# The lower parts of the experts' products: on VectorE, one or two places behind each product, where they were on GpSimd

## The chip, the cores and the metric

One core of one Trainium2 chip runs the kernel. The metric is the device time of one execution in microseconds, as the median of several runs. Below, TensorE (PE), VectorE (DVE), ScalarE (ACT), GpSimd (POOL) and SyncE (SP) are the core's engines; each has a queue of its own, worked off in order, and they wait for each other by semaphores.

## What is computed

```python
def reference(x, tok_emb, codebook, proj_w, W_in, a_param, G, gate_w, up_w, down_w, lora_A, lora_B):
    h = where(text, tok_emb[x], codebook[x - 8000] @ proj_w.T)      # 2048 tokens, D = 512
    # gated linear recurrence on layernorm(h)
    gates = einsum('bse,fe->bsf', ln(h), W_in)
    a = exp(-8 * sigmoid(gates[..., 512:]) * softplus(a_param))
    b = sqrt(1 - a * a) * sigmoid(gates[..., :512]) * ln(h)
    h = h + associative_scan(a, b)
    # eight experts with 64 features each, top 2 of a softmax, and a LoRA branch
    y = ln(h)
    w = top-2 weights of softmax(y @ G)
    gated = silu(einsum('bsh,efh->bsef', y, gate_w)) * einsum('bsh,efh->bsef', y, up_w)
    out = einsum('bsef,bse,ehf->bsh', gated, w, down_w)
    out = out + einsum('bser,bse,ehr->bsh', einsum('bsh,erh->bser', y, lora_A), w, lora_B)
    return h + out
```

## The kernel before, in words

The 2048 tokens go in NB = 4 blocks of BT = 512. A block passes an embedding, a first normalisation, the gates (8 products of 512x512, two for each of four chunks of 128 channels), the recurrence over the tokens, a second normalisation and the experts. Every matmul is split into three: each operand is kept as a high part, rounded to fp32r, and a low part, the rest; the high-high, high-low and low-high products are added up (split_product, lines L281 to L283). So for every operand there are two steps: a copy that rounds (ScalarE) and a subtraction that leaves the low part.

The order of all work on each engine is written out by hand. Block b's experts run together with the recurrence of block b + 1: for blocks 0 and 1 this is one loop of two turns (Fori), block 2 and block 3 follow in straight code. Block 3 has no recurrence beside its experts.

In the experts of a block, TensorE makes for each chunk c = 0 to 3 (128 expert features, that is two experts) the gate product and the up product into four PSUM banks (ring 0 to 3), then the LoRA product. VectorE's silu_up(b, c) takes them: it multiplies the tanh that ScalarE has left in prod[c % 3] with the gate bank (this sets gate_used) and with the up bank (up_used). TensorE's spread gives every feature the weight of its expert, in a bank; weigh(b, n) multiplies prod with it. n is the place in ORDER = (0, 1, 2, LORA, 3). ScalarE's high_prod(b, n) copies the product to xg_hi (prod_hi_ready), and the low part, prod - xg_hi, goes to xg_lo (prod_lo_ready). At last the "down" products (down_part, tile "rows") read both parts chunk by chunk, in the order of ORDER, for four tiles j of 128 tokens; finish(b, j) adds them to hidden.

The banks are reused, so TensorE waits for VectorE inside a block: expert(b, 3, 1), the last up product, goes to bank 1, which silu_up(2) reads in its first step (gate_used of 3). The two tanh slots that come round again wait too: ScalarE's silu(b, 3) waits for prod_lo_ready of 1, the LoRA copy for that of 2. In the "down" product of the first tile TensorE waits for prod_lo_ready of n + 1 ahead of chunk n.

recur(b, c) on VectorE is a multiplication (L851) and a scan (L856) of 128x512, and after the last chunk a product of 128x4, the carry (L861). It waits for mix_ready, ScalarE's square roots. norm_1 and norm_2 are VectorE's normalisations of one tile, and mix_in adds the recurrence's result, turned back by TensorE, to hidden and takes its statistics; inverse_std on GpSimd makes the reciprocal deviations from them.

Of the kernel before, what the change touches and what calls it, by code (L numbers as in the profile page):

```python
# [27 lines left out]
F32 = mybir.dt.float32  # L28
F32R = mybir.dt.float32r
I32 = mybir.dt.int32  # L30
ALU = mybir.AluOpType
# [8 lines left out]
NB = T // BT  # L40
# [9 lines left out]
GC = KC + 1  # L50
LORA = KC
ORDER = (0, 1, 2, LORA, 3)
# [6 lines left out]
def tower_program(nc, ids, tok_emb, codebook, proj, w_in, a_param, router, w_ffn,  # L59
                  identity, selector, rank, out):  # L60
    ctx = ExitStack()
    with ctx:
        def sb(name, shape, dt=F32):
            return ctx.enter_context(nc.sbuf_tensor(name, shape, dt))

        def sem(name):
            return ctx.enter_context(nc.semaphore(name))
# [19 lines left out]
        xg_hi = sb("xg_hi", [P, GC, BT], F32R)  # L87
        xg_lo = sb("xg_lo", [P, GC, BT], F32R)
# [6 lines left out]
        prod = sb("prod", [P, 3, BT])  # L95
# [7 lines left out]
        moments1 = sb("moments1", [P, TT, 2])  # L103
        moments2 = sb("moments2", [P, TT, 2])
        rstd1 = sb("rstd1", [P, TT, 1])
# [64 lines left out]
        prod_hi_ready = sem("prod_hi_ready")  # L170
# [8 lines left out]
        stats1_done = sem("stats1_done")  # L179
# [22 lines left out]
        rstd1_ready = sem("rstd1_ready")  # L202
        rstd2_ready = sem("rstd2_ready")
        prod_lo_ready = sem("prod_lo_ready")
# [40 lines left out]
        def register_wait_ends(eng):  # L245


            eng.sem_inc(wait_carrier, 1)
# [516 lines left out]
        def _(dve):  # L765
# [76 lines left out]
            def clamp(b, c):  # L842

                dve.wait_ge(exp_done, 2 * (KC * b + c) + 1)
                dve.tensor_scalar(mix[:, c, :], mix[:, c, :], 1.0, None, ALU.min)\
                    .then_inc(clamped, 1)

            def recur(b, c):

                dve.wait_ge(mix_ready, KC * b + c + 1)  # L850
                dve.tensor_tensor(chan[:, c, :], chan[:, c, :], mix[:, c, :], ALU.mult)\  # L851
                    .then_inc(b_ready, 1)
                dve.wait_ge(b_ready, KC * b + c + 1)
                if c == 0:
                    dve.wait_ge(carried, b + 1)
                dve.tensor_tensor_scan(chan[:, c, :], decay[:, c, :], chan[:, c, :],  # L856
                                       initial=carry[:, c, :], op0=ALU.mult, op1=ALU.add)\
                    .then_inc(scanned, 1)
                if c == KC - 1:
                    dve.wait_ge(scanned, KC * (b + 1))  # L860
                    dve.tensor_tensor(carry[:, :, :], chan[:, :, BT - 1:BT],  # L861
                                      keep[:, b, :].unsqueeze(2), ALU.mult).then_inc(carried, 1)
# [64 lines left out]
            def silu_up(b, c):  # L927

                gate_bank, up_bank = ((1, 2), (3, 0), (1, 3), (2, 1))[c]
                slot = prod[:, c % 3, :]  # L930
                dve.wait_ge(silu_tanh, KC * b + c + 1)
                dve.scalar_tensor_tensor(slot, slot, 1.0, ring[gate_bank][:, :],
                                         ALU.add, ALU.mult).then_inc(gate_used, 1)
                dve.wait_ge(gate_used, KC * b + c + 1)
                dve.wait_ge(expert_done, 2 * KC * b + 2 * c + 2)
                dve.tensor_tensor(slot, slot, ring[up_bank][:, :], ALU.mult).then_inc(up_used, 1)

            def weigh(b, n):

                c = ORDER[n]  # L940
                slot = prod[:, c % 3, :]
                if c == LORA:
                    dve.wait_ge(lora_copied, b + 1)
                else:
                    dve.wait_ge(up_used, KC * b + c + 1)
                dve.wait_ge(spread_done, GC * b + n + 1)
                dve.tensor_tensor(slot, slot, ring[(2, 0, 3, 2, 1)[n]][:, :], ALU.mult)\  # L947
                    .then_inc(weighted, 1)

            def finish(b, j):  # L950
                dve.wait_ge(down_done, TT * b + j + 1)
                dve.tensor_tensor(hidden[:, TT * b + j, :], hidden[:, TT * b + j, :],  # L952
                                  rows[j % 2][:, :], ALU.add).then_inc(finished, 1)
# [154 lines left out]
            def experts(b, recur_next, embed_next):  # L1108
                route_steps(b, 1, 3)
                if recur_next:  # L1110
                    for c in range(KC):
                        clamp(b + 1, c)
                silu_up(b, 0)
                route_steps(b, 4, ROUTE)
                silu_up(b, 1)
                if embed_next:
                    embed(b + 2, 2)
                weigh(b, 0)
                if recur_next:
                    recur(b + 1, 0)  # L1120
                    recur(b + 1, 1)
                silu_up(b, 2)
                weigh(b, 1)
                if recur_next:
                    recur(b + 1, 2)
                silu_up(b, 3)
                weigh(b, 2)
                if recur_next:
                    recur(b + 1, 3)
                weigh(b, 3)  # L1130
                weigh(b, 4)

            with dve.Fori(0, NB - 2) as i:
                gates(i + 1, True)
# [35 lines left out]
        def _(pool):  # L1170
# [29 lines left out]
            def inverse_std(b, moments, rstd, stats_done, done, count, first=0, last=TT):  # L1200

                pool.wait_ge(stats_done, 2 * (TT * b + last))
                register_wait_ends(pool)
                pool.tensor_scalar(rstd[:, first:last, :], moments[:, first:last, 1:2], EPS, None,  # L1204
                                   ALU.add).then_inc(done, 1)
                pool.wait_ge(done, count + 1)
                pool.tensor_tensor(rstd[:, first:last, :], rstd[:, first:last, :],  # L1207
                                   minus_half[:, first:last, :], ALU.pow).then_inc(done, 1)
# [13 lines left out]
                for c in range(KC):  # L1222
                    whole_x(b, c)

            def experts(b, embed_next):
                if embed_next:
                    inverse_std(b + 2, moments1, rstd1, stats1_done, rstd1_ready, 2 * (b + 3))
                for n, c in enumerate(ORDER):
                    pool.wait_ge(prod_hi_ready, GC * b + n + 1)
                    pool.tensor_tensor(xg_lo[:, c, :], prod[:, c % 3, :],  # L1230
                                       xg_hi[:, c, :].bitcast(F32), ALU.subtract)\
                        .then_inc(prod_lo_ready, 1)

            def low_win(m):
                pool.wait_ge(win_hi_ready, m + 1)
                pool.tensor_tensor(win_part(win_lo, m), win_raw(m),
# [52 lines left out]
            with pool.Fori(0, NB - 2) as i:  # L1289
                split_latents(i + 2, i)  # L1290
                gates(i + 1)
                experts(i, True)
            gates(NB - 1)
            experts(NB - 2, False)
            inverse_std(NB - 1, moments2, rstd2, stats2_done, rstd2_ready, 2 * (NB - 1))
            experts(NB - 1, False)

# [47 lines left out]
```

## Time and profile before

| | us |
|---|---|
| median of 3 runs | 342.62 |
| lowest and highest | 342.08, 344.48 |
| profiled execution, its own time | 343.81 |
| profiled execution, span from first to last instruction | 342.0 |

The profile is of one execution. Its span is the time from the first to the last instruction, and 1.8 us of its time lie around it. All times of rows are counted from the span's start. In a timeline's row stand start, duration, engine, line, operation, what is written and read; "x2" is a row of two such operations one after the other. Durations of neighbours on VectorE overlap a little, so the distance of two starts is what an operation takes of the queue. A square bracket holds the idle time of the engine before the row and what ended it. The mean granted clock of TensorE is 0.984 of full speed.

### The profile page before, as it was taken

The page shows a single profiled execution, that of the slowest core. Times are in us where ns is not written, and L with a number is a line of the kernel's source. Part 1 is how long each engine was busy: PE and PEld are TensorE (multiplying, and loading weights), DVE is VectorE, ACT ScalarE, POOL GpSimd, SP SyncE. Part 2 cuts the span into 40 slices and gives each one's busy share as a digit, 9 for nine tenths or more (in the row PEclk, how much of TensorE's full clock was granted, in tenths as well). Part 3 has the DMA queues.
Part 4 walks back from the last instruction along what each step waited for, and adds up shares of the span by engine and source line. Part 5 has one row for each costly group of instructions (what it writes and reads, how often), then busy time and mean ns, then how long its engine had stood idle before and what let it go on. Part 6 is the DMA issues. An engine that isn't in the chain of part 4 may idle for free.

```text
span 342.0 us, 4315 instructions
## 1 busy us (share of the span) xinstructions
PE 304.8 (89%) x1446; PEld 247.0 (72%) x1446; DVE 228.7 (67%) x422; ACT 129.7 (38%) x201; POOL 125.3 (37%) x109
## 2 busy tenths in 40 slices
PE   0577974999799999999799999998899998999996
PEld 0356853877578877888578877886688876888884
DVE  5576889697878996306968996348626998344331
ACT  5133953671571822222471732123363621112210
POOL 7788879855700254000700353007000361001230
PEclk9999898799999999999999999999999999999999
DMA  4275510022000001100000001100000001200002
GB/s 112 82 267 169 211 63 1 7 78 79 0 3 0 0 2 52 70 0 0 0 0 0 0 0 61 63 1 0 0 3 0 0 2 46 77 3 0 0 31 92
DMA packets 6591, 13.47 MB, mean 39 GB/s; under 512 B 1738, under 2 KB 2073, under 8 KB 6576
## 3 DMA queue, kind: packets, MB, share of 16 engines
q1 hardware_dynamic: 4352, 10.05, 8.2%
q0 software_dynamic: 1792, 2.91, 3.0%
q10 hardware_dynamic: 432, 0.33, 0.3%
q8 instruction: 8, 0.13, 0.2%
q14 instruction: 7, 0.06, 0.1%
HBM read 10.90 MB, written 4.19 MB: 44 GB/s over the span
## 4 chain that ended last, share of the span: by engine, by line
PE 50%; DVE 19%; issue 14%; POOL 11%; DMA 1%; ACT 1%; POOLq 0%; DVEq 0%
PE ring L281 10%; PE ring L282 10%; PE ring L283 10%; POOL xg_lo L1230 5%; PE rows L281 4%; PE rows L283 4%; PE rows L282 4%; DVE chan L839 3%; PE turn L312 3%; DVE normed L798 3%; DVE chan L856 3%; POOL rstd L1207 2%; POOL hidden L1177 2%; PE turn L343 1%; DVE chan L851 1%
## 5 line engine op out<-in xcount | busy, mean ns | idle before, releaser
L1230 POOL TENSOR_TENSOR xg_lo<-prod,xg_hi 128x512 fp32r<-128x512 f32 x20 | 33.2, 1670 | 84.3 <-ACT xg_hi L652 84.3
L281 PE MATMUL ring<-x_hi,ffn_hi 128*128 128x512 f32 x144 | 56.9, 395 | 0.0
L283 PE MATMUL ring<-x_hi,ffn_lo 128*128 128x512 f32 x144 | 56.3, 391 | 0.0
L282 PE MATMUL ring<-x_lo,ffn_hi 128*128 128x512 f32 x144 | 56.1, 390 | 0.0
L281 PE MATMUL ring<-xg_hi,win_hi 128*128 128x512 f32 (+1 forms) x108 | 41.0, 380 | 0.0
L1204 POOL TENSOR_SCALAR rstd<-moments 128x4 f32<-128x4 f32 (+1 forms) x9 | 2.4, 262 | 104.2 <-DVE moments L775 104.1
L283 PE MATMUL ring<-xg_hi,win_lo 128*128 128x512 f32 (+1 forms) x108 | 39.6, 367 | 0.0
L282 PE MATMUL ring<-xg_lo,win_hi 128*128 128x512 f32 (+1 forms) x108 | 39.6, 366 | 0.0
L281 PE MATMUL rows<-ffn_hi,xg_hi 128*128 128x512 f32 x80 | 32.6, 407 | 1.5 <-POOL xg_lo L1230 1.5
L312 PE MATMUL turn<-ident,normed 128*128 128x128 f32 x120 | 18.9, 289 | 15.7 <-DVE normed L798 7.4
L798 DVE TENSOR_SCALAR normed<-hidden,moments,rstd 128x512 f32<-128x512 f32 (+1 forms) x32 | 26.2, 839 | 9.1 <-POOL rstd L1207 8.7
L282 PE MATMUL rows<-ffn_lo,xg_hi 128*128 128x512 f32 x80 | 31.3, 391 | 0.0
L283 PE MATMUL rows<-ffn_hi,xg_lo 128*128 128x512 f32 x80 | 31.3, 391 | 0.0
L283 PEld LDWEIGHTS ring<-x_hi,ffn_lo 128*128 128x128 f32 x144 | 27.0, 188 | 5.8
L281 PEld LDWEIGHTS ring<-x_hi,ffn_hi 128*128 128x128 f32 x144 | 27.1, 188 | 5.5
L282 PEld LDWEIGHTS ring<-x_lo,ffn_hi 128*128 128x128 f32 x144 | 27.1, 188 | 5.5
L312 PEld LDWEIGHTS turn<-ident,normed 128*128 128x128 f32 x120 | 13.8, 145 | 22.2 <-DVE normed L798 8.7
L952 DVE TENSOR_TENSOR hidden<-hidden,rows 128x512 f32 (+1 forms) x16 | 10.9, 687 | 26.2 <-PE rows L283 26.2
L652 ACT ACTIVATE xg_hi<-prod 128x512 fp32r<-128x512 f32 x20 | 12.5, 632 | 29.8 <-DVE prod L947 29.8
L1177 POOL DMA_INDIRECT latents<-codebook,image_idx x16 | 21.9, 1370 | 4.9 <-issue 4.2
L283 PEld LDWEIGHTS ring<-xg_hi,win_lo 128*128 128x128 f32 x108 | 20.3, 188 | 3.4
L281 PEld LDWEIGHTS ring<-xg_hi,win_hi 128*128 128x128 f32 x108 | 20.4, 189 | 3.2 <-DVE xg_lo L805 0.4
(149 smaller groups left out, 615.7 us busy)
## 6 DMA issues: line engine op xcount, KB each, us to landing
out<-hidden SPq DMA_DIRECT2D x16, 256.0 KB, 2.0
hidden<-w_ffn SPq DMA_DIRECT2D x4, 512.0 KB, 6.0
decay<-w_in SPq DMA_DIRECT2D x2, 512.0 KB, 4.8
mix<-w_in SPq DMA_DIRECT2D x2, 512.0 KB, 6.5
prod<-w_ffn SPq DMA_DIRECT2D x2, 512.0 KB, 3.7
chan<-w_ffn SPq DMA_DIRECT2D x1, 512.0 KB, 3.5
chan<-proj ACTq DMA_DIRECT2D x1, 256.0 KB
latents<-codebook,image_idx POOLq DMA_INDIRECT x16, 2.9
```

Of the source, the lines that this page charges most:

```text
L281: pe.matmul(acc, w_hi, x_hi, start=first, stop=False)
L282: pe.matmul(acc, w_hi, x_lo, start=False, stop=False)
L283: return pe.matmul(acc, w_lo, x_hi, start=False, stop=last)
L312: mm = pe.transpose(bank[:, c * P:(c + 1) * P], normed[:, j % 2, c * P:(c + 1) * P], ident[:, :])
L652: act.activation(xg_hi[:, c, :], prod[:, c % 3, :], ACT.Copy)\
L798: dve.tensor_scalar(normed[:, j % 2, :], hidden[:, TT * b + j, :], moments[:, j, 0:1], rstd[:, j, :], ALU.subtract, ALU.mult)\
L839: dve.scalar_tensor_tensor(chan[:, c, :], mix[:, c, :], 1.0, chan[:, c, :], ALU.add, ALU.mult).then_inc(gated, 1)
L856: dve.tensor_tensor_scan(chan[:, c, :], decay[:, c, :], chan[:, c, :], initial=carry[:, c, :], op0=ALU.mult, op1=ALU.add)\
L952: dve.tensor_tensor(hidden[:, TT * b + j, :], hidden[:, TT * b + j, :], rows[j % 2][:, :], ALU.add).then_inc(finished, 1)
L1177: pool.indirect_dma_start(out=dst(j), out_offset=None, in_=table, in_offset=bass.IndirectOffsetOnAxis(ap=idx[:, t:t + 1], axis=0), bounds_ ...
L1207: pool.tensor_tensor(rstd[:, first:last, :], rstd[:, first:last, :], minus_half[:, first:last, :], ALU.pow).then_inc(done, 1)
L1230: pool.tensor_tensor(xg_lo[:, c, :], prod[:, c % 3, :], xg_hi[:, c, :].bitcast(F32), ALU.subtract)\
```

## The change

GpSimd's experts function with its five subtractions per block goes. VectorE gets low_prod(b, n), the same subtraction with the same wait for prod_hi_ready and the same signal prod_lo_ready, at written-out places of its queue: place 0 behind recur(b + 1, 0), place 1 ahead of silu_up(b, 3), place 2 behind weigh(b, 3), places 3 and 4 behind weigh(b, 4). On GpSimd inverse_std stays where it was in the loop; in straight code the last inverse_std of block NB - 1 is no longer behind subtractions. Nothing changes on TensorE, ScalarE and SyncE.

```diff
--- before.py
+++ after.py
@@ -947,6 +947,13 @@
                 dve.tensor_tensor(slot, slot, ring[(2, 0, 3, 2, 1)[n]][:, :], ALU.mult)\
                     .then_inc(weighted, 1)
 
+            def low_prod(b, n):
+                c = ORDER[n]
+                dve.wait_ge(prod_hi_ready, GC * b + n + 1)
+                dve.tensor_tensor(xg_lo[:, c, :], prod[:, c % 3, :],
+                                  xg_hi[:, c, :].bitcast(F32), ALU.subtract)\
+                    .then_inc(prod_lo_ready, 1)
+
             def finish(b, j):
                 dve.wait_ge(down_done, TT * b + j + 1)
                 dve.tensor_tensor(hidden[:, TT * b + j, :], hidden[:, TT * b + j, :],
@@ -1118,17 +1125,23 @@
                 weigh(b, 0)
                 if recur_next:
                     recur(b + 1, 0)
+                low_prod(b, 0)
+                if recur_next:
                     recur(b + 1, 1)
                 silu_up(b, 2)
                 weigh(b, 1)
                 if recur_next:
                     recur(b + 1, 2)
+                low_prod(b, 1)
                 silu_up(b, 3)
                 weigh(b, 2)
                 if recur_next:
                     recur(b + 1, 3)
                 weigh(b, 3)
+                low_prod(b, 2)
                 weigh(b, 4)
+                low_prod(b, 3)
+                low_prod(b, 4)
 
             with dve.Fori(0, NB - 2) as i:
                 gates(i + 1, True)
@@ -1221,15 +1234,6 @@
                 inverse_std(b - 1, moments2, rstd2, stats2_done, rstd2_ready, 2 * (b - 1))
                 for c in range(KC):
                     whole_x(b, c)
-
-            def experts(b, embed_next):
-                if embed_next:
-                    inverse_std(b + 2, moments1, rstd1, stats1_done, rstd1_ready, 2 * (b + 3))
-                for n, c in enumerate(ORDER):
-                    pool.wait_ge(prod_hi_ready, GC * b + n + 1)
-                    pool.tensor_tensor(xg_lo[:, c, :], prod[:, c % 3, :],
-                                       xg_hi[:, c, :].bitcast(F32), ALU.subtract)\
-                        .then_inc(prod_lo_ready, 1)
 
             def low_win(m):
                 pool.wait_ge(win_hi_ready, m + 1)
@@ -1289,11 +1293,9 @@
             with pool.Fori(0, NB - 2) as i:
                 split_latents(i + 2, i)
                 gates(i + 1)
-                experts(i, True)
+                inverse_std(i + 2, moments1, rstd1, stats1_done, rstd1_ready, 2 * (i + 3))
             gates(NB - 1)
-            experts(NB - 2, False)
             inverse_std(NB - 1, moments2, rstd2, stats2_done, rstd2_ready, 2 * (NB - 1))
-            experts(NB - 1, False)
 
 
 
```

VectorE's queue in the loop, the experts' part from weigh(b, 0) to silu_up(b, 3), before (L851 and L856 are recur, L932 and L936 silu_up, L947 weigh; REGISTER_ALU rows belong to waits):

```order
L947 TENSOR_TENSOR prod<-prod,ring 128x512
L851 TENSOR_TENSOR chan<-chan,mix 128x512
L856 SCALAR_TENSOR_TENSOR chan<-decay,carry,chan 128x512
L851 TENSOR_TENSOR chan<-chan,mix 128x512
L856 SCALAR_TENSOR_TENSOR chan<-decay,carry,chan 128x512
L932 SCALAR_TENSOR_TENSOR prod<-prod,ring 128x512
```

The same place now:

```order
L947 TENSOR_TENSOR prod<-prod,ring 128x512
L851 TENSOR_TENSOR chan<-chan,mix 128x512
L856 SCALAR_TENSOR_TENSOR chan<-decay,carry,chan 128x512
L953 TENSOR_TENSOR xg_lo<-prod,xg_hi 128x512
L851 TENSOR_TENSOR chan<-chan,mix 128x512
L856 SCALAR_TENSOR_TENSOR chan<-decay,carry,chan 128x512
L932 SCALAR_TENSOR_TENSOR prod<-prod,ring 128x512
```

The subtraction L953 of place 0 stands between the recurrence's first and second chunk, and silu_up(b, 2) (L932) one row further down.

VectorE's queue at the end of block 2's experts, where mix_in of block 3 follows (L861 is the carry, L793 and L771 are mix_in), before:

```order
L856 SCALAR_TENSOR_TENSOR chan<-decay,carry,chan 128x512
L861 TENSOR_TENSOR carry<-chan,keep 128x4
L947 TENSOR_TENSOR prod<-prod,ring 128x512 x2
L793 TENSOR_TENSOR hidden<-hidden,turn 128x512 x2
L771 BN_STATS stats<-hidden 128x6 x2
```

The same place now:

```order
L856 SCALAR_TENSOR_TENSOR chan<-decay,carry,chan 128x512
L861 TENSOR_TENSOR carry<-chan,keep 128x4
L947 TENSOR_TENSOR prod<-prod,ring 128x512
L953 TENSOR_TENSOR xg_lo<-prod,xg_hi 128x512
L947 TENSOR_TENSOR prod<-prod,ring 128x512
L953 TENSOR_TENSOR xg_lo<-prod,xg_hi 128x512 x2
L793 TENSOR_TENSOR hidden<-hidden,turn 128x512 x2
```

Three subtractions stand ahead of mix_in (L793), one between the two weigh and two behind them.

## Rows read from the trace of the kernel before

**Rows 1.** The page's part 1: busy time, share, instructions of each engine.

```profile
PE 304.8 (89%) x1446; PEld 247.0 (72%) x1446; DVE 228.7 (67%) x422; ACT 129.7 (38%) x201; POOL 125.3 (37%) x109
```

**Rows 2.** The page's groups by line: busy, mean ns | idle before, releaser.

```profile
L1230 POOL TENSOR_TENSOR xg_lo<-prod,xg_hi 128x512 fp32r<-128x512 f32 x20 | 33.2, 1670 | 84.3 <-ACT xg_hi L652 84.3
```

**Rows 3.** Timeline of TensorE, first block: start us, us, instruction, idle time before.

```profile
116.97 0.40 PE L404 MATMUL ring<-xg_hi,select 128*128 128x512 f32 x1
...
119.93 0.39 PE L281 MATMUL ring<-x_hi,ffn_hi 128*128 128x512 f32 x1
...
127.92 0.50 PE L281 MATMUL rows<-ffn_hi,xg_hi 128*128 128x512 f32 x1 [0.27 <-POOL xg_lo L1230]
...
131.31 0.39 PE L283 MATMUL rows<-ffn_hi,xg_lo 128*128 128x512 f32 x1
...
132.16 0.50 PE L281 MATMUL rows<-ffn_hi,xg_hi 128*128 128x512 f32 x1 [0.46 <-POOL xg_lo L1230]
```

**Rows 4.** Timeline of GpSimd, first block.

```profile
125.61 2.26 POOL L1230 TENSOR_TENSOR xg_lo<-prod,xg_hi 128x512 fp32r<-128x512 f32 x1 [1.65 <-ACT xg_hi L652]
```

**Rows 5.** Timeline of VectorE, first block.

```profile
116.98 0.67 DVE L851 TENSOR_TENSOR chan<-chan,mix 128x512 f32<-128x512 f32 x1
...
118.88 0.66 DVE L932 SCALAR_TENSOR_TENSOR prod<-prod,ring 128x512 f32<-128x512 f32 x1
...
125.50 1.28 DVE L856 TENSOR_TENSOR_SCAN chan<-decay,carry,chan 128x512 f32<-128x512 f32 x1
...
126.92 0.96 DVE L861 TENSOR_TENSOR carry<-chan,keep 128x4 f32<-128x4 f32 x1
...
127.81 1.27 DVE L947 TENSOR_TENSOR prod<-prod,ring 128x512 f32<-128x512 f32 x2
...
129.00 1.96 DVE L798 TENSOR_SCALAR normed<-hidden,moments,rstd 128x512 f32 x2
```

**Rows 6.** Timeline of ScalarE, first block.

```profile
117.72 0.62 ACT L652 ACTIVATE xg_hi<-prod 128x512 fp32r<-128x512 f32 x1
```

**Rows 7.** Groups by line and shape of VectorE: busy, mean ns.

```profile
L957 DVE TENSOR_TENSOR win_lo<-decay,win_hi 128x512 fp32r<-128x512 f32 x4 | 2.6, 685 | 0.0
```

**Rows 8.** Timeline of VectorE, recurrence ahead of the loop.

```profile
76.33 1.28 DVE L856 TENSOR_TENSOR_SCAN chan<-decay,carry,chan 128x512 f32<-128x512 f32 x1
...
77.65 0.16 DVE L861 TENSOR_TENSOR carry<-chan,keep 128x4 f32<-128x4 f32 x1
```

**Rows 9.** Timeline of ScalarE, third block.

```profile
268.59 0.62 ACT L652 ACTIVATE xg_hi<-prod 128x512 fp32r<-128x512 f32 x1
```

**Rows 10.** Timeline of VectorE, third block.

```profile
267.91 0.67 DVE L851 TENSOR_TENSOR chan<-chan,mix 128x512 f32<-128x512 f32 x1
...
269.81 0.67 DVE L932 SCALAR_TENSOR_TENSOR prod<-prod,ring 128x512 f32<-128x512 f32 x1
...
278.55 1.27 DVE L947 TENSOR_TENSOR prod<-prod,ring 128x512 f32<-128x512 f32 x2
...
279.75 1.27 DVE L793 TENSOR_TENSOR hidden<-hidden,turn 128x512 f32<-128x512 f32 x2
```

**Rows 11.** Timeline of TensorE, third block.

```profile
277.60 1.09 PE L343 MATMUL turn<-ident,chan 128*128 128x128 f32 x8 [0.48 <-DVE chan L856]
...
287.51 1.06 PE L312 MATMUL turn<-ident,normed 128*128 128x128 f32 x8 [0.97 <-DVE normed L798]
```

**Rows 12.** Timelines of VectorE and TensorE, last block.

```profile
325.23 1.29 DVE L947 TENSOR_TENSOR prod<-prod,ring 128x512 f32<-128x512 f32 x2 [2.23 <-ACT prod L678]
...
326.27 0.39 PE L281 MATMUL rows<-ffn_hi,xg_hi 128*128 128x512 f32 x1
```

**Rows 13.** TensorE's idle time; windows: busy of PE, PEld, DVE, ACT, POOL, clock, DMA.

```profile
33.74 1.04 PE L293 MATMUL turn<-ident,latent_parts 128*128 128x128 f32 x4 [2.01 <-DVE latent_parts L1028]
...
35.00:36.00 1.00, 1.00 (x4) 0.79 (x3) 1.00 (x1) 0.98 (x2) 1.00 (x2) 0.50 1.08 442
...
85.00:98.00 13.00, 10.74 (x55) 8.21 (x54) 11.21 (x13) 7.69 (x13) 7.10 (x6) 1.00 0.00 0
```

## Prediction, made before the changed kernel ran

> **What bounds the kernel now.** I read the busy shares first. TensorE is busy for 304.8 of 342.0 us, VectorE for 228.7, GpSimd for 125.3 [rows 1]. So TensorE is the engine to follow: an edit of the others counts where TensorE waits for them. The groups by line then give the size of what is moved: twenty subtractions L1230 on GpSimd, 33.2 us, mean 1670 ns, where GpSimd's idle time before them is put down to ScalarE's copy L652 [rows 2]. Mean times say nothing of where they stand, so the rest comes from the timeline of the first block's experts, one engine at a time. The second block repeats it to some hundredths, 76.46 us later.
>
> There TensorE issues without a gap up to 127.5 us. Then two short idle times, 0.27 and 0.46 us, end with a GpSimd subtraction [rows 3]: the third one (ORDER place 2) ends at 125.61 + 2.26 = 127.87 [rows 4], and the "down" product's third chunk starts at 127.92; the fifth one holds the matmul at 132.16. These are all that TensorE pays to GpSimd in a block. VectorE on the other hand goes without a pause from 116.98 to 130.9 [rows 5]: it is the busier engine in just this stretch, and it feeds TensorE. The reader is to see two distances. gate_used of silu_up(2) is set by the row at 118.88 (end 119.54), and the matmul that needs its bank, the first of expert(3,1), is at 119.93: twelve matmuls of expert(3,0) after the spread at 116.97 [rows 3, 5]. The slack is 0.39 us. And high part 0 is ready only at 117.72 + 0.62 = 118.34 [rows 6].
>
> **The cost of one step.** A subtraction of 128x512 with both inputs in SBUF on VectorE takes 685 ns [rows 7]; two operations in a row of nearly that length take 1.27 us [rows 5], so each takes 0.60 us of the queue, and 0.68 at most. On GpSimd the mean was 1.67. Twenty of them bring VectorE 20 x 0.60 = 12 us; whether it pays depends on place.
>
> **First and second block (the loop).** (1) The new low_prod(b, 0) stands behind recur(b+1, 0). VectorE comes to it at 116.98, its input is there at about 118.34 + 0.06 = 118.40: a wait of 1.42 us, with recur 1 and silu_up(2) queued behind it. Recur 1 starts at 119.00 instead of 116.98, 2.02 us late, and so does silu_up(2): gate_used 3 is set at 121.56. TensorE, ready at 119.93, waits until 121.6, some 1.7 us, which is new. Nothing else is late yet: ScalarE's tanh for silu_up(3), behind weigh 1 (end 123.0) and its copy, ends at 124.2, the bank of the LoRA product is free at 123.0. (2) low_prod(b, 1) comes at 124.8, its input at 123.6 (the same copy): no wait, 0.60 us more, 2.62 in all. TensorE is itself 1.7 us late by now, so silu_up(3) and its spreads stay ahead of it. (3) The carry, a product of 128x4, took 0.96 us and ended at 127.88, just as the GpSimd subtraction did [rows 4, 5]. Before the loop, with no GpSimd subtraction beside it, it took 0.16, and the scan before it starts 1.48 us before the carry's end, against 2.38 [rows 5, 8]. With no GpSimd subtraction left, I put weigh(b, 3) 1.45 us behind the scan's start instead of 2.31, a gain of 0.86. The scan starts at 125.50 + 2.62 = 128.12, weigh 3 at 129.57, low_prod(b, 2) at 130.17, and ends at 130.85. Here low part 2 is made behind weigh 3, where it had gone on beside the recurrence. TensorE, whose first two chunks end at about 129.2, starts the third at 130.90 instead of 127.92: **2.98 us late**. (4) Low parts 3 and 4 are ready at 132.1 and 132.95. TensorE comes to the fifth chunk at 130.90 + (131.31 + 0.23 - 127.92) = 134.52, so the wait before 132.16 is gone, 0.62 us, and with it about 0.11 for the slower restart (0.34 to the next matmul, where 0.23 is usual). Left is 2.98 - 0.73 = **2.25 us**. The two norm_1 of the next block, at 132.95, end by 134.9 even if they still take 1.96, while their transposes stand nine matmuls behind 134.52, at 136.6: covered. From there all that follows in the block hangs on TensorE, so 2.25 us stay. Two blocks: 4.5.
>
> One rule bears on (3). The Trainium skill, "SBUF — State Buffer", section "SBUF: two separate sides", says that a VectorE operation with two SBUF inputs and a GpSimd operation reading SBUF take a shared pair of ports by exclusive lock, and the later one waits for the whole of the other. By it, the carry's wait goes. If the carry were long for another reason, each of three blocks would lose 0.86 us more, some 2.6 in all. The two ends at 127.87 and 127.88 agree with the lock.
>
> **Third block.** Here scan, transposition back and normalisation of the last block hang on VectorE's own queue. Low part 0 can start at 268.59 + 0.62 + 0.06 = 269.27 [rows 9]; before, recur 1 started at 267.91 and silu_up(2) at 269.81 [rows 10]. Recur 1 is then at 269.87, 1.96 late. Add 0.60 for low_prod 1 (2.56), take off 0.84 at the carry (1.72), add low_prods 2 and 3 (2.92). Low_prod 4 must wait for weigh 4 and a copy: weigh 4 at 278.55 + 0.60 + 1.72 + 0.60 = 281.47, its end 282.15, the copy's at 282.8, low_prod 4 at 282.87, which is 0.2 more than the queue alone. mix_in starts 0.60 later, at 283.47 instead of 279.75 [rows 10]. That is **3.7 us**. Statistics, rstd and norm_2 follow back to back, and TensorE already waited for them 0.97 us before 287.51 [rows 11]. It will turn chan back at 280.2 instead of 277.60 and catch up none of it. So the third block costs 3.7.
>
> **Last block.** No recurrence. Low_prod 0 and 1 fit in waits of VectorE, which is idle 2.2 us before weigh 3 alone [rows 12]. Low part 2 stands behind weigh 3, which waits for the LoRA copy: 325.23 + 0.60 = 325.83, so it is ready at 326.5, and TensorE wants it at 326.27. With the restart 0.35 us. Low part 4 is ready at 328.5, wanted at 330.0.
>
> **Sum:** 2.25 x 2 + 3.7 + 0.35 = 8.55 us. The profiled execution took 343.81 us with a span of 342.0; it becomes 352.4, span 350.6. The median of the runs is 342.62, 1.2 lower, and gives **351.2 us**, 2.5% slower. That 1% is about what a measurement of this kernel can tell from no change. The terms are chained in dependent steps of some hundredths each, so -1.5 to +1 around it.
>
> **Rivals.**
> (A) Faster: the subtraction itself is the price, not its place. The condition is that high part 0 is there when VectorE comes to it (116.98, not 118.34), and that silu_up(2) keeps within 0.39 us. Then the idle times 0.27 and 0.46, with two restarts 0.9 per block, go in two blocks and the carry's 0.84 comes off the third block's chain: 342.6 - 1.8 - 0.8 = 340.0. For it: 0.68 against 1.67 us, the locks gone. Against it: the copy's row at 117.72. The Trainium skill, "GPSIMD Engine Reference", section "Elementwise — side-by-side cycle accounting", says to use VectorE for elementwise work; by it this change gains. Chance 0.05.
> (B) Hardly slower: TensorE makes up what it lost in the loop, through slack that I do not see, and only the third block's chain counts: 342.6 + 3.7 = 346.3; with a part of that hidden too, within 1% (345 to 346). The gates' stage shows waits of TensorE, but they come out of its own transposes, so I hold little of it. Chance 0.10, half of it within 1%.
> (C) The carry stays long: 351.2 + 2.6 = 353.8. Chance 0.07.
> (D) TensorE's clock falls at the new waits of 1.7 us. In the three microseconds from 34 to 37 the granted clock was 0.50, that is 1.2 in place of 2.4 GHz, after 2.01 us of idle time [rows 13]; half of three is 1.5 us lost. With one to four such falls: 352.7 to 357.2. Against it: the granted clock is 1.00 from 85 to 98 us, which holds 2.26 us of idle time of TensorE in pieces. Chance 0.13.
> The forecast, 349.7 to 352.2, keeps 0.65.
>
> **How the numbers follow.** The range leaves out A, B up to 347.5 and D beyond two falls, and takes in C and the bounds of the carry: 347.5 to 354.5. The time of A is 0.8% below before, just inside 1%, so 0.02 of A lies beyond and 0.03 within. Faster 0.02; within 1%, with half of B, 0.08; slower 0.90.
>
> **What the changed profile would show.** VectorE idle 1.3 to 1.4 us before the first low part, with ScalarE's xg_hi as releaser, in three blocks; TensorE idle about 1.7 us before a ring matmul, with VectorE's L932 as releaser, where it had none; idle about 1.7 before the third chunk of "down" in the loop and none before the fifth; the carry near 0.16 us; norm_1 shorter than 0.98 us each; mix_in of the third block 3.7 us later in relation to the block; GpSimd without L1230. I am wrong if the first low part does not wait, if TensorE's wait at expert(3,1) is under 1 us, or if the gates' stage becomes shorter than before.

## The result, and the profile after

| | before | after |
|---|---|---|
| median, us | 343.55 (4 runs) | 351.51 (4 runs) |
| lowest and highest | 342.08, 344.51 | 350.68, 352.12 |
| ratio, with its 95% interval | | 1.0223 (1.019 to 1.0257) |
| profiled execution, us | 343.81 | 350.68 |
| its span | 342.0 | 348.9 |

The change makes the kernel 2.2% slower, some 7.7 us. (The ratio is estimated from all runs, so it is not exactly that of the two medians, which lie 7.96 us apart.) That it is slower is clear; whether by 2% or by a little less the interval leaves open. 8.55 us were forecast, which lies in the interval (6.5 to 8.8 us). First the page of the changed kernel: busy times, then three groups by line (busy, mean ns | idle time before, releaser), which answer to [rows 1, 2].

```profile
PE 305.0 (87%) x1446; PEld 246.1 (71%) x1446; DVE 237.2 (68%) x442; ACT 129.6 (37%) x201; POOL 93.0 (27%) x89
...
L281 PE MATMUL ring<-x_hi,ffn_hi 128*128 128x512 f32 x144 | 57.3, 398 | 4.6 <-DVE prod L932 4.6
...
L281 PE MATMUL rows<-ffn_hi,xg_hi 128*128 128x512 f32 x80 | 32.2, 403 | 3.1 <-DVE xg_lo L953 3.0
...
L652 ACT ACTIVATE xg_hi<-prod 128x512 fp32r<-128x512 f32 x20 | 12.6, 631 | 38.8 <-DVE prod L947 38.8
```

TensorE does the same work in the same 305 us. Its idle time has grown where it was forecast: 4.6 us ahead of a ring matmul with VectorE's L932 (silu_up) as releaser, which had none, and 3.0 ahead of the "down" product with VectorE's L953 in GpSimd's place. VectorE is busy for 237.2 us, 8.5 more; GpSimd for 93.0, 32.3 less. By busy time alone that is a good trade.

The timeline of VectorE in the first block answers to [rows 5] (start, duration, line, operation, idle time before):

```profile
116.64 0.69 DVE L953 TENSOR_TENSOR xg_lo<-prod,xg_hi 128x512 fp32r<-128x512 f32 x1 [1.31 <-ACT xg_hi L652]
...
119.17 0.66 DVE L932 SCALAR_TENSOR_TENSOR prod<-prod,ring 128x512 f32<-128x512 f32 x1
...
126.39 1.28 DVE L856 TENSOR_TENSOR_SCAN chan<-decay,carry,chan 128x512 f32<-128x512 f32 x1
...
127.81 0.16 DVE L861 TENSOR_TENSOR carry<-chan,keep 128x4 f32<-128x4 f32 x1
...
127.93 0.69 DVE L947 TENSOR_TENSOR prod<-prod,ring 128x512 f32<-128x512 f32 x1
...
128.54 0.68 DVE L953 TENSOR_TENSOR xg_lo<-prod,xg_hi 128x512 fp32r<-128x512 f32 x1
...
131.13 1.00 DVE L798 TENSOR_SCALAR normed<-hidden,moments,rstd 128x512 f32 x2
```

And of ScalarE, the copy that makes high part 0, as in [rows 6]:

```profile
115.99 0.62 ACT L652 ACTIVATE xg_hi<-prod 128x512 fp32r<-128x512 f32 x1
```

TensorE there, as in [rows 3]:

```profile
119.89 0.50 PE L281 MATMUL ring<-x_hi,ffn_hi 128*128 128x512 f32 x1 [1.53 <-DVE prod L932]
...
129.28 0.50 PE L281 MATMUL rows<-ffn_hi,xg_hi 128*128 128x512 f32 x1 [1.49 <-DVE xg_lo L953]
```

Read them in this order. ScalarE's copy ends at 115.99 + 0.62 = 116.61, and VectorE, idle for 1.31 us, starts the first low part at 116.64. Recurrence and silu_up(2) are queued behind it; silu_up(2) starts at 119.17 and ends at 119.83, and TensorE, idle for 1.53 us, goes on at 119.89. The carry takes 0.16 us, where it took 0.96. Low part 2 ends at 129.22 and TensorE, idle for 1.49 us, starts the third chunk at 129.28. There is no wait ahead of the fifth.

Execution times of this kernel scatter by some 2 us, and the two traces differ by 1.75 us already ahead of the first block's experts, where the code is the same. So the blocks are compared by distances between four events on TensorE, the first transposition of norm_2 in each gates' stage. Before:

```profile
89.64 0.63 PE L312 MATMUL turn<-ident,normed 128*128 128x128 f32 x4 [0.79 <-DVE normed L798]
...
166.13 0.63 PE L312 MATMUL turn<-ident,normed 128*128 128x128 f32 x4 [0.79 <-DVE normed L798]
...
235.61 0.63 PE L312 MATMUL turn<-ident,normed 128*128 128x128 f32 x4 [0.19 <-DVE normed L798]
```

After:

```profile
87.89 0.63 PE L312 MATMUL turn<-ident,normed 128*128 128x128 f32 x4 [0.79 <-DVE normed L798]
...
166.63 0.63 PE L312 MATMUL turn<-ident,normed 128*128 128x128 f32 x4 [0.77 <-DVE normed L798]
...
238.37 0.63 PE L312 MATMUL turn<-ident,normed 128*128 128x128 f32 x4 [0.17 <-DVE normed L798]
```

With 287.51 in [rows 11] and 293.93 below, and the ends of the spans:

| stretch | before | after | more | forecast |
|---|---|---|---|---|
| start to first event | 89.64 | 87.89 | -1.75 | 0 |
| with the first block's experts | 76.49 | 78.74 | 2.25 | 2.25 |
| with the second's | 69.48 | 71.74 | 2.26 | 2.25 |
| with the third's | 51.90 | 55.56 | 3.66 | 3.7 |
| rest, with the last block's | 54.49 | 54.97 | 0.48 | 0.35 |

Behind the first event the changed kernel takes 8.65 us more. The first row is no part of the change: the kernels below share that code too and reach the event between 88.1 and 90.0 us. TensorE's clock may be a part of it: in that stretch the granted clock is 0.50 from 34 to 37 us and from 58 to 64 us in the trace before, and from 52 to 54 us and from 59 to 61 us in the changed one. How much of the 1.75 us this makes is not shown.

The third block, VectorE as in [rows 10]:

```profile
272.00 0.69 DVE L953 TENSOR_TENSOR xg_lo<-prod,xg_hi 128x512 fp32r<-128x512 f32 x1 [1.25 <-ACT xg_hi L652]
...
274.53 0.66 DVE L932 SCALAR_TENSOR_TENSOR prod<-prod,ring 128x512 f32<-128x512 f32 x1
...
282.97 0.69 DVE L947 TENSOR_TENSOR prod<-prod,ring 128x512 f32<-128x512 f32 x1
...
284.77 1.47 DVE L953 TENSOR_TENSOR xg_lo<-prod,xg_hi 128x512 fp32r<-128x512 f32 x2
...
286.16 1.28 DVE L793 TENSOR_TENSOR hidden<-hidden,turn 128x512 f32<-128x512 f32 x2
```

TensorE as in [rows 11]:

```profile
282.91 1.09 PE L343 MATMUL turn<-ident,chan 128*128 128x128 f32 x8 [1.19 <-DVE chan L856]
...
286.90 1.25 PE L343 MATMUL turn<-ident,chan 128*128 128x128 f32 x8 [0.83 <-DVE hidden L793]
...
293.93 1.06 PE L312 MATMUL turn<-ident,normed 128*128 128x128 f32 x8 [1.00 <-DVE normed L798]
```

From the first low part (272.00; forecast 269.27, and the event at 238.37 is 2.76 later than the one at 235.61) VectorE never rests until mix_in at 286.16. TensorE waits 1.19 us for the scan, 0.83 for mix_in and 1.00 for the normalisation: it catches up nothing.

### The profile page after: what moved, and what is told of

Its sections match the earlier page's. It is cut to its first block, busy times and chain, and to the rows that moved or that the text cites. A ratio compares the mean times of both kernels' runs of the same rounds, so it can differ in the third digit from the quotient of the medians.

```text
span 348.9 us, 4305 instructions
## 1 busy us (share of the span) xinstructions
PE 305.0 (87%) x1446; PEld 246.1 (71%) x1446; DVE 237.2 (68%) x442; ACT 129.6 (37%) x201; POOL 93.0 (27%) x89
## 4 chain that ended last, share of the span: by engine, by line
PE 49%; DVE 24%; issue 10%; ACT 6%; POOL 5%; DMA 1%; POOLq 0%; DVEq 0%
PE ring L281 9%; PE ring L283 9%; PE ring L282 9%; PE rows L281 4%; DVE chan L856 4%; PE rows L283 4%; PE rows L282 4%; DVE chan L839 3%; DVE normed L798 3%; PE turn L312 2%; DVE chan L851 2%; DVE xg_lo L953 2%; POOL hidden L1190 2%; ACT mix L623 2%; PE turn L343 1%
## 5 line engine op out<-in xcount | busy, mean ns | idle before, releaser
L798 DVE TENSOR_SCALAR normed<-hidden,moments,rstd 128x512 f32<-128x512 f32 (+1 forms) x32 | 24.4, 784 | 9.2 <-POOL rstd L1220 8.8
L959 DVE TENSOR_TENSOR hidden<-hidden,rows 128x512 f32 (+1 forms) x16 | 10.9, 686 | 23.4 <-PE rows L283 23.4
L793 DVE TENSOR_TENSOR hidden<-hidden,turn 128x512 f32 (+1 forms) x16 | 10.2, 681 | 18.6 <-PE turn L343 18.6
L282 PEld LDWEIGHTS ring<-xg_lo,win_hi 128*128 128x128 f32 x108 | 20.4, 189 | 2.9
```

The source lines that it names most:

```text
L282: pe.matmul(acc, w_hi, x_lo, start=False, stop=False)
L793: dve.tensor_tensor(hidden[:, TT * b + t, :], hidden[:, TT * b + t, :], turn[(t + 1) % 2][:, :], ALU.add).then_inc(mixed, 1)
L798: dve.tensor_scalar(normed[:, j % 2, :], hidden[:, TT * b + j, :], moments[:, j, 0:1], rstd[:, j, :], ALU.subtract, ALU.mult)\
```

## The experiments

All are compared with the kernel before on the same chip. "Place" is the theory of the prediction: what counts is where each subtraction stands in VectorE's queue, above all the wait for high part 0. "Load" is the rival: twenty subtractions in this queue cost time wherever they stand. Differences by block are made with the events of the table above, in us against before.

| kernel | median, us | ratio (95%) | 1st block | 2nd | 3rd | rest |
|---|---|---|---|---|---|---|
| changed | 351.51 | 1.0223 (1.019 to 1.0257) | 2.25 | 2.26 | 3.66 | 0.48 |
| low part 0 later | 350.13 | 1.0179 (1.0121 to 1.0237) | 1.30 | 2.46 | 2.31 | 0.41 |
| that, and low part 2 sooner | 346.67 | 1.0095 (1.0065 to 1.0124) | 0.69 | 0.18 | 2.34 | 0.04 |
| wait alone in the old place | 352.86 | 1.0271 (1.0225 to 1.0318) | 2.37 | 2.42 | 3.81 | 0.46 |
| low part 0 alone on VectorE | 348.98 | 1.0157 (1.0107 to 1.0207) | 1.97 | 2.02 | 1.99 | -0.02 |
| changed, spare work on GpSimd | 356.92 | 1.0387 (1.036 to 1.0415) | 4.57 | 3.07 | 4.54 | 0.47 |
| places 2 and 4 on VectorE | 342.32 | 0.9952 (0.9932 to 0.9973) | -1.05 | -0.98 | -0.21 | -0.02 |
| place 2 on VectorE | 343.26 | 0.999 (0.9974 to 1.0006) | -0.18 | -0.12 | -0.20 | 0.58 |

**Low part 0 alone.** The kernel before, with one subtraction in its new place:

```diff
                 if recur_next:
                     recur(b + 1, 0)
+                low_prod(b, 0)
+                if recur_next:
                     recur(b + 1, 1)
                 silu_up(b, 2)
...
                 for n, c in enumerate(ORDER):
+                    if n == 0:
+                        continue
                     pool.wait_ge(prod_hi_ready, GC * b + n + 1)
```

> The kernel before with low part 0 alone on VectorE, at the place of the change (behind recur(b + 1, 0)); the four others stay on GpSimd. Theory 'place': silu_up(b, 2) and everything behind it come 2.0 us later, in three blocks, nothing in the last, and the carry stays near 0.96 us: 6.0 us over the kernel before, ratio 1.0175, which is 6.0 of the 8.6 of the whole change. Rival 'load': a fifth of the subtractions moved costs a fifth, 1.7 us, ratio 1.005.

By block 1.97, 2.02, 1.99 and -0.02, 5.96 in all, and the ratio of 1.0157 is 5.4 us with an interval of 3.7 to 7.1. A fifth of the moved work carries over two thirds of the loss; "load", with 1.7 us, is outside that interval. VectorE, the first subtraction and the carry:

```profile
116.79 0.69 DVE L953 TENSOR_TENSOR xg_lo<-prod,xg_hi 128x512 fp32r<-128x512 f32 x1 [1.32 <-ACT xg_hi L652]
...
127.35 0.96 DVE L861 TENSOR_TENSOR carry<-chan,keep 128x4 f32<-128x4 f32 x1
```

TensorE, first block:

```profile
120.04 0.50 PE L281 MATMUL ring<-x_hi,ffn_hi 128*128 128x512 f32 x1 [1.54 <-DVE prod L932]
...
128.35 0.50 PE L281 MATMUL rows<-ffn_hi,xg_hi 128*128 128x512 f32 x1 [0.44 <-POOL xg_lo L1241]
...
132.59 0.50 PE L281 MATMUL rows<-ffn_hi,xg_hi 128*128 128x512 f32 x1 [0.47 <-POOL xg_lo L1241]
```

The wait of 1.32 us and TensorE's of 1.54 are those of the changed kernel; the waits for GpSimd stay (0.44 and 0.47), as does the long carry. So the first low part's 2.0 us go through undiminished.

**Low part 0 later.** The changed kernel, with one subtraction moved:

```diff
                 if recur_next:
                     recur(b + 1, 0)
-                low_prod(b, 0)
-                if recur_next:
                     recur(b + 1, 1)
                 silu_up(b, 2)
+                low_prod(b, 0)
```

> The changed kernel with one edit: low_prod(b, 0) stands behind silu_up(b, 2), where its input has been ready for 1.9 us, in place of behind recur(b + 1, 0). Theory 'place': the wait of 1.3 to 1.4 us and the 0.6 us ahead of silu_up(b, 2) go. VectorE then brings low part 2 to TensorE 1.56 us later than before the change, less 0.73 for the removed wait ahead of the fifth chunk: 0.83 us per loop block, 1.76 in the third block, 0.35 in the last: 3.8 us over the kernel before, ratio 1.011, no wait of TensorE ahead of expert(3, 1). Rival 'load': the 12 us of subtractions in VectorE's queue are the price wherever they stand; then the ratio stays at 1.022 to 1.025.

The time fell less than expected: 6.2 us are left (interval 4.2 to 8.1), where 3.8 were expected. The expected ratio of 1.011 is outside the interval, and by the interval alone this kernel is not told from the changed one, so the time by itself decides nothing between "place" and "load". In the profile it is 6.5 us behind the first event, and the trace says what the other 2.7 are. (a) My sum for the third block left one subtraction out: 1.20 - 0.84 + 3 x 0.60 + 0.20 = 2.36, not 1.76, and 2.31 were measured. (b) TensorE has no wait at expert(3, 1) any more, as expected, and waits once, ahead of the third chunk, but for 2 us. In both loop blocks:

```profile
130.36 0.50 PE L281 MATMUL rows<-ffn_hi,xg_hi 128*128 128x512 f32 x1 [2.12 <-DVE xg_lo L953]
...
207.67 0.50 PE L281 MATMUL rows<-ffn_hi,xg_hi 128*128 128x512 f32 x1 [1.94 <-DVE xg_lo L953]
```

Windows around the second wait (us, then busy time of PE, PEld, DVE, ACT, POOL, and the granted clock of TensorE ahead of the last two figures):

```profile
206.00:208.00 2.00, 0.33 (x1) 0.30 (x2) 1.87 (x5) 0.63 (x1) 0.00 (x0) 1.00 0.00 0
...
208.00:209.00 1.00, 1.00 (x5) 0.72 (x4) 0.91 (x3) 0.63 (x1) 0.00 (x0) 0.70 0.00 0
...
209.00:210.00 1.00, 1.00 (x4) 0.81 (x3) 1.00 (x3) 0.00 (x0) 0.00 (x0) 0.50 0.00 0
...
210.00:211.00 1.00, 1.00 (x4) 0.81 (x3) 0.52 (x2) 0.00 (x0) 0.00 (x0) 0.50 0.00 0
...
211.00:212.00 1.00, 1.00 (x4) 0.77 (x4) 0.00 (x0) 0.00 (x0) 0.00 (x0) 0.60 0.00 0
```

Behind the wait the granted clock is at 0.50, 1.2 GHz, for some three microseconds, and the second block costs 2.46 us in place of the 0.83 expected, 1.6 more. That is the prediction's rival D, in this profile and not in that of the changed kernel. In the first block the same kernel waited 2.12 us and the clock stayed at 1.00. (c) In the first block, VectorE's operations are slowed once. VectorE:

```profile
117.23 0.82 DVE L851 TENSOR_TENSOR chan<-chan,mix 128x512 f32<-128x512 f32 x1
...
118.08 1.65 DVE L856 TENSOR_TENSOR_SCAN chan<-decay,carry,chan 128x512 f32<-128x512 f32 x1
```

GpSimd at that time:

```profile
116.16 1.34 POOL L1205 CAST latent_parts<-latents 128x256 fp32r x1
...
117.69 0.96 POOL L1208 TENSOR_TENSOR latent_parts<-latents,latent_parts 128x256 fp32r<-128x256 f32 x1 [0.19 <-POOL latent_parts L1205]
```

The scan takes 1.65 us in place of 1.28 and the multiplication 0.82 in place of 0.67. Having no subtractions to wait for, GpSimd runs ahead into the next turn of the loop and splits latents (L1205, L1208), beside the recurrence. Before the change it did so at 132 us, behind its last subtraction. In the changed kernel GpSimd runs ahead in the same way:

```profile
114.18 1.34 POOL L1206 CAST latent_parts<-latents 128x256 fp32r x1
```

But there VectorE stands idle from 115.33 to 116.64, while GpSimd's subtraction L1209 goes on from 115.71 to 116.45. The second turn has no such work behind it, and there the scan takes 1.29 again. These 0.5 us are the difference of 1.30 and 0.83.

**Low part 2 sooner as well.**

```diff
                     recur(b + 1, 3)
-                weigh(b, 3)
                 low_prod(b, 2)
+                weigh(b, 3)
                 weigh(b, 4)
```

> As the run before it, and low_prod(b, 2) stands ahead of weigh(b, 3) instead of behind it. Theory 'place': low part 2 is 0.60 us earlier in the loop (0.23 us per loop block left) and the last block's 0.35 goes, the third block's 1.76 stays: 2.2 us over the kernel before, ratio 1.0065; TensorE's wait ahead of the third chunk of the down product is about 1.0 us shorter than in the changed kernel by then 0.96 against the kernel before. Rival 'load': ratio 1.022 to 1.025.

2.2 us were expected; with the third block's forgotten 0.60 it is 2.8, and 3.3 were measured (2.2 to 4.3). The second block costs 0.18 where 0.23 was expected, the rest 0.04 where nothing was; the first block's 0.69 holds the same 0.5 from GpSimd's split. So 5.4 us of the changed kernel's 8.65 behind the first event come back although all twenty subtractions are still on VectorE: that part is place, not load. The 2.34 us that the third block keeps are load, though: there mix_in stands behind all five subtractions in VectorE's own queue, and 5 x 0.60 us less the 0.84 of the carry, with 0.20 of waiting for the last copy, is 2.36. Here TensorE's single waits are 1.49 and 1.28 us, and the clock holds.

**The wait alone.** The changed kernel with the wait where it was and the subtraction behind silu_up(2):

```diff
                 if recur_next:
                     recur(b + 1, 0)
-                low_prod(b, 0)
+                dve.wait_ge(prod_hi_ready, GC * b + 1)
+                register_wait_ends(dve)
                 if recur_next:
                     recur(b + 1, 1)
                 silu_up(b, 2)
+                low_prod(b, 0)
```

> The changed kernel with the wait for high part 0 where it was (behind recur(b + 1, 0)) and the subtraction itself behind silu_up(b, 2). Theory 'place', in its form of the prediction (VectorE's queue up to low part 2 and mix_in sets the end, not TensorE's first wait): the wait of 1.3 us still delays all behind it, so the time is that of the changed kernel, ratio 1.023 to 1.025, though TensorE's wait ahead of expert(3, 1) falls from 1.53 to about 0.9 us. Rival 'first wait': TensorE's wait at expert(3, 1) is what is paid; then 0.6 us less in each of three blocks, ratio 1.018. Rival 'the operation, not the wait': ratio 1.011, as with the subtraction moved alone.

9.3 us (7.7 to 10.9), by block 2.37, 2.42, 3.81, 0.46: that of the changed kernel with 0.1 to 0.2 us more in each of the first three blocks (VectorE's wait is 1.43 us here, 1.31 there). TensorE in the first block:

```profile
119.70 0.50 PE L281 MATMUL ring<-x_hi,ffn_hi 128*128 128x512 f32 x1 [1.05 <-DVE prod L932]
...
129.69 0.50 PE L281 MATMUL rows<-ffn_hi,xg_hi 128*128 128x512 f32 x1 [2.17 <-DVE xg_lo L953]
```

Its wait at expert(3, 1) is shorter by 0.48 us, and the one for the third chunk longer by 0.68. The first wait is thus no price of its own, since VectorE's queue behind it sets the time at which the third chunk can start. That is how the prediction had counted it.

**Spare work on GpSimd.** The changed kernel, with a subtraction that nobody needs:

```diff
+            def spare_low(b):
+                pool.wait_ge(prod_hi_ready, GC * b + 3)
+                pool.tensor_tensor(normed[:, 1, :], win_part(win_hi, 0).bitcast(F32),
+                                   win_part(win_lo, 0).bitcast(F32), ALU.subtract)\
+                    .then_inc(spare_done, 1)
...
                 low_prod(b, 4)
+                if recur_next:
+                    dve.wait_ge(spare_done, b + 1)
...
+                spare_low(i)
             gates(NB - 1)
+            spare_low(NB - 2)
```

> The changed kernel, and GpSimd makes one spare subtraction of 128x512 per block (of two weight tiles, into a half of normed that is free then) when high part 2 is ready, in blocks 0 to 2; nobody needs its result. Theory 'lock': it is held off by the scan of recur(b + 1, 3), then holds off the carry until its own end; the carry is near 1 us again in place of 0.16, weigh(b, 3) and low parts 2 to 4 come some 0.95 us later, 2.8 us over the changed kernel in all, ratio 1.031 to 1.034 to the kernel before. Rival 'the carry is short for another reason': carry 0.16, ratio as the changed kernel, 1.022 to 1.025.

VectorE's scan and carry:

```profile
127.69 1.28 DVE L857 TENSOR_TENSOR_SCAN chan<-decay,carry,chan 128x512 f32<-128x512 f32 x1
...
129.11 0.95 DVE L862 TENSOR_TENSOR carry<-chan,keep 128x4 f32<-128x4 f32 x1
```

GpSimd's spare subtraction:

```profile
127.80 2.24 POOL L1243 TENSOR_TENSOR normed<-win_hi,win_lo 128x512 f32<-128x512 f32 x1 [12.28 <-ACT xg_hi L653]
```

It starts just after the scan (127.69), takes 2.24 us (a GpSimd subtraction with no scan beside it took 1.29 in the kernel with places 2 and 4 below), and the carry ends at 130.06, at most 0.02 us behind its end at 130.04. So the pair of long durations of before is one lock, now made and unmade at will; the rule of the Trainium skill ("SBUF — State Buffer", section "SBUF: two separate sides") and the traces agree: the long duration on GpSimd is the scan's, that on VectorE is GpSimd's. The second and third block are 0.81 and 0.88 us worse than in the changed kernel, near the 0.95 expected. The first is worse by 2.3. There TensorE waits for 2.23 us, and the granted clock falls behind it, to 0.50 to 0.57 from 132 to 135 us:

```profile
131.31 0.50 PE L282 MATMUL rows<-ffn_hi,xg_hi 128*128 128x512 f32 x1 [2.23 <-DVE xg_lo L954]
...
133.00:134.00 1.00, 1.00 (x4) 0.81 (x3) 1.00 (x3) 0.00 (x0) 0.00 (x0) 0.50 0.00 0
```

With nearly the same wait of 2.22 us in the second block, the clock stayed at 1.00. In the profile the kernel is thus 4.0 us behind the changed one: 2.5 from the lock in three blocks and 1.5 from the clock. The median is 5.4 us over that of the changed kernel, and the ratio of 1.0387 (from 1.036) lies above the 1.031 to 1.034 expected. The 1.4 us beyond the profile's 4.0 stay open; this profile is of the fastest of four executions, and whether the clock falls more often in the others no trace shows. What the run decides, it decides by the carry's row and by the second and third block.

**The version that the numbers point to.** Two of the subtractions do not cost when they stand right, and TensorE's two short waits of before were for them. The kernel before, with place 2 between the two operations of recur 3 and, in the loop, place 4 behind weigh 4 (each engine has a semaphore of its own for its low parts):

```diff
                 weigh(b, 2)
                 if recur_next:
-                    recur(b + 1, 3)
+                    recur(b + 1, 3, lambda: low_prod(b, 2))
+                else:
+                    low_prod(b, 2)
                 weigh(b, 3)
                 weigh(b, 4)
+                if not isinstance(b, int):
+                    low_prod(b, 4)
```

> The kernel before with low part 2 on VectorE between the multiplication and the scan of recur(b + 1, 3), and in the loop low part 4 on VectorE behind weigh(b, 4); the others stay on GpSimd. Theory 'place': both waits of TensorE for low parts in the loop go (0.5 us ahead of the third chunk, 0.73 ahead of the fifth, with their restarts), and the carry is short in block 2 (0.24 us): 2.7 us under the kernel before, ratio 0.992. Rival 'load': VectorE's queue is too full in this stretch for any subtraction; ratio 1.000 to 1.005.

It is the fastest kernel, 0.5% under before (0.3 to 0.7%), that is 1.6 us (0.9 to 2.3). The 2.7 us expected, ratio 0.992, lie outside that interval: the gain is there, and smaller. In the profile it is 2.3 us behind the first event, by block -1.05, -0.98, -0.21. TensorE has no wait left in the two loop blocks' "down" products. VectorE, first block:

```profile
123.61 0.69 DVE L865 TENSOR_TENSOR chan<-chan,mix 128x512 f32<-128x512 f32 x1
...
124.40 0.69 DVE L969 TENSOR_TENSOR xg_lo<-prod,xg_hi 128x512 fp32r<-128x512 f32 x1
...
126.42 0.16 DVE L877 TENSOR_TENSOR carry<-chan,keep 128x4 f32<-128x4 f32 x1
...
128.52 1.28 DVE L969 TENSOR_TENSOR xg_lo<-prod,xg_hi 128x512 fp32r<-128x512 f32 x1 [0.70 <-ACT xg_hi L666]
```

From the multiplication to the scan, which starts at 125.01, it is 1.40 us where it was 0.72 (124.78 to 125.50): place 2 costs the queue 0.68 us. From the scan to weigh 3, at 126.54, it is 1.53 where it was 2.31: the short carry gives back 0.78, since GpSimd is at rest then. Place 4 waits 0.70 us and then takes 1.28 in place of 0.69, beside GpSimd's subtraction of place 3 (127.97 to 129.26); only norm_1 stands behind it, which is not wanted yet.

With place 2 alone:

> As the run before it, but low part 4 stays on GpSimd everywhere: only place 2 is on VectorE. Theory 'place': GpSimd makes low parts 3 and 4 one behind the other as before and ends them 0.2 us sooner, so TensorE's wait moves from the third chunk (gone) to the fifth (about 0.9 us): 0.2 us less per loop block and 0.24 in the third block, ratio 0.998. Rival 'each wait of TensorE counts by itself': 0.5 us less per loop block, ratio 0.996.

-0.18, -0.12 and -0.20 in the blocks, and a ratio of 0.999 (0.9974 to 1.0006): no difference that the runs can tell, and the rival's 0.996 is out. (A further 0.58 us lies behind VectorE's very last addition, in the writing of the output: 3.9 us from its start to the end of the span, where it was 3.3. No run shows its cause.) TensorE, first block:

```profile
129.81 0.50 PE L288 MATMUL rows<-ffn_hi,xg_hi 128*128 128x512 f32 x1 [0.27 <-POOL xg_lo L1254]
...
131.23 0.50 PE L288 MATMUL rows<-ffn_hi,xg_hi 128*128 128x512 f32 x1 [0.46 <-POOL xg_lo L1254]
```

The waits of 0.27 and 0.46 us have not gone, they have moved behind, to the fourth and fifth chunk, both for GpSimd. Its two last subtractions set the end already, so taking place 2 away gains next to nothing by itself; the gain comes when place 4 goes too. Place 4 alone was not run.

## Why the prediction was right, point by point

- **What bounds the kernel.** TensorE where it waits for others, and VectorE's full queue there: in the loop the kernels above move with the places and not with the number of subtractions. In the third block the number counts as well.
- **The loop blocks.** Forecast 2.25 us each, measured 2.25 and 2.26. That this fits to a hundredth is luck: with the events set against each other, TensorE starts the third chunk 3.11 us late in the first block (129.28 against 127.92, and 1.75 for the earlier start), not 2.98, and the removed wait gives back 0.86, not 0.73. Most of the first miss is the way from the scan's start to weigh 3, 1.54 us (126.39 to 127.93), not 1.45. The two misses cancel. The steps inside are near too: VectorE's wait 1.42 forecast and 1.31 measured, TensorE's 1.7 and 1.53, at the third chunk "about 1.7" and 1.49. I counted waits from starts to starts, and the profile's idle time begins when the last matmul's modelled end is over; so the idle times are shorter than the delays.
- **The carry.** Forecast 0.16, measured 0.16; the lock is shown by the spare work, not only by the two ends that agree. Rival C is out.
- **The third block.** Forecast 3.7, measured 3.66. That TensorE catches up nothing holds.
- **The last block.** Forecast 0.35, measured 0.48: a small term, mis-sized by 0.13.
- **Faster (A) and hardly slower (B).** The condition of A, that high part 0 is there in time, did not hold, and B's hidden slack is not there: of what the queue loses in the loop, only the removed wait ahead of the fifth chunk comes back. The version with places 2 and 4 shows that VectorE for such work pays where the place allows it: in the profile 2.0 us in the loop, where A named 1.8, and 0.2 in the third block, where it named 0.8; by the runs 1.6 in all.
- **The clock (D).** In the profiled execution of the changed kernel it did not fall behind the new waits of 1.5 us. It did in the profiles of two experiments, behind waits of 1.94 and 2.23 us, so it was a real danger, and giving it a chance was right. Whether it fell in the other three executions of the changed kernel, two of which have a span 1.3 to 1.4 us longer, is not known.
- **The total.** 8.55 forecast, 8.65 behind the first event in the profiles, 7.7 by the ratio. The spans of the two profiles differ by 6.9, which is the 8.65 less the 1.75 ahead of the first event. The forecast time of 351.2 us is nearer to the 351.51 measured than its parts are, by chance: it started from a median before of 342.62, which is 343.55 with the fourth run, 0.9 more, and added 0.6 to 0.9 us too much.

What the prediction did not see is GpSimd's run-ahead into the next turn: of the moved step only the locks in its old place were counted, not what the freed engine does next. It cost nothing in the changed kernel because VectorE was waiting just then, and 0.5 us as soon as that wait was removed.

## What to carry to other kernels

Before moving an operation to a faster engine, read what stands behind it in that engine's queue and who waits for that: here 0.6 us of work took a wait of 1.3 us with it and carried both past the step that feeds TensorE. Put it where its input has long been there, and where nothing urgent follows; the same twenty operations cost 8.65 us or 3.3, and two of them, rightly placed, gained 1.6. Where nothing but that queue leads to the end, as in the third block, every operation ahead of the step that is waited for is paid in full. When an engine is freed, look up what it starts earlier.

## What the runs showed of the hardware

- A 128x4 product on VectorE with both inputs in SBUF took 0.95 to 1.05 us with a 128x512 subtraction of GpSimd under way, and 0.16 without, ending within 0.02 us of GpSimd's. A GpSimd subtraction started beside a scan took 2.24 in place of 1.29. Two low parts in a row on VectorE took 1.47 or 1.29 us, the longer where the last had to wait for its copy.
- TensorE's granted clock went from 1.00 to 0.50 for about three microseconds behind idle times of 1.94, 2.01 and 2.23 us, and stayed at 1.00 behind 2.12 to 2.22 us at other times (four times in the loops of three kernels) and behind the loops' waits of 1.5 us. A fall in the loop cost 1.5 and 1.6 us more than the wait itself. In the changed kernel, ahead of the first block, it fell behind two shorter idle times that stand close together:

```profile
49.10 0.66 PE L312 MATMUL turn<-ident,normed 128*128 128x128 f32 x4 [1.79 <-DVE normed L798]
...
52.00:53.00 1.00, 1.00 (x4) 0.81 (x3) 1.00 (x1) 0.00 (x0) 1.00 (x2) 0.50 0.00 0
```

The second of them is 0.75 us, ahead of 50.51. So idle times of about 2 us on TensorE can cost such a fall, and one profile does not tell whether they will.
